# An autoencoder's forward pass on one core: GpSimd loads part of the last two input tiles instead of storing part of two output tiles

## The chip, the cores and the metric

The kernel runs on one core of one Trainium2 chip. The metric is the device time of one execution in microseconds (us), lower is better. The time of a kernel is the median of several runs. One more execution was recorded by the hardware profiler; all rows below are from that one.

## What is computed

```python
x: (1024, 10202) float32     w: (10202, 32) float32     b: (32,) float32
h = sigmoid(x @ w + b)       # (1024, 32)
y = sigmoid(h @ w.T)         # (1024, 10202)
```

x is read once and y is written once, 41.8 MB each. Everything is float32.

## The kernel before

**Tiles and chunks.** The 1024 rows are 8 tiles of 128 rows, one row to a partition. The 10202 columns are 5 chunks of 2048 (the last one overlaps the one ahead of it). `x_sb` and `y_sb` hold two tiles each: tile t lives in the half `t % 2`, called `parity` in the code. So the buffer for tile t+2 comes free when tile t has been read.

**TensorE (PE).** A chunk is 4 rounds of 4 blocks of 128 columns. PE transposes the blocks of a round into PSUM (`turn`, the matmuls at L403), VectorE copies the round to `turned` (L332), and one chunk step later PE multiplies it with `w` and adds it up (`add`, L410). After five chunks `add_quarters` (L418) folds the partial sums, ScalarE makes `h_sb` (L290), and `decode` (L428) multiplies h with the transposed w for one chunk of logits at a time, two groups of which ScalarE turns into `y_sb` by a sigmoid (L277). A step of PE, `chunk_step`, is: transpose chunk c of tile t, add up chunk c-1, decode chunk c-1 of tile t-1. There are 8 x 5 such steps in one order, and after them the last tile is decoded. At the first chunk of each move (c = 0 and c = 3, `MOVES = [0, 3]`) PE waits for the load of x (`x_loaded`).

**Loads of x.** Each tile from 2 on is loaded by SyncE in two DMAs: k = 0 with columns 0 to 6143 (3072 KB, 128 rows of 24,576 bytes) and k = 1 with the other 4058 columns (2029 KB, 128 rows of 16,232 bytes). SyncE waits on `round_turned`, a count of PE's transposed rounds (20 to a tile), and issues the load of tile t+2 when PE has transposed the same columns of tile t (L168). SyncE's DMAs stand in queue q1.

**Stores of y.** ScalarE issues the stores from between its sigmoids (`store`, L259; L250 for the first chunk of tiles 0 and 6), again one of 6144 and one of 4058 columns to a tile. They stand in queue q10.

**GpSimd.** It issues four pairs of DMAs in queue q0 (L215 and L219). `store_rows` stores columns 6144 to 8153 (2010 columns, `WIDE_COLS`) of tiles 3 and 5, first 126 rows and then the last 2. 126 rows are cut evenly over 14 of the core's 16 DMA engines, 9 rows to each. Between them stand small DMAs into a buffer that is never read (`move_few`, 5 + 11 and 6 + 10 rows of 16 bytes), which move the place in the circle of engines at which the next DMA of GpSimd begins. ScalarE's own store of the second part of tiles 3 and 5 is cut to the other 2048 columns.

**What sets the order.** Nothing but these queues and semaphores. A DMA of SyncE or ScalarE has 128 rows, 8 to each of the 16 DMA engines.

Of the kernel before, what the change touches and what calls it, by code (L numbers as in the profile page):

```python
# [5 lines left out]
def rec_autoencoder(nc: bass.Bass, x: bass.AP, w: bass.AP, b: bass.AP, y: bass.AP):  # L6
# [17 lines left out]
    P = 128  # L24
# [18 lines left out]

    WIDE_TILES = [3, 5]
    WIDE_ROWS = 126
    AHEAD = [5, 6]
    BETWEEN = [11, 10]
# [1 line left out]
    HALF = (WIDE_COLS.stop - WIDE_COLS.start) // 2  # L51
    assert WIDE_COLS.start + 2 * HALF == WIDE_COLS.stop and WIDE_ROWS % 14 == 0
    assert all((AHEAD[n] + 14 + BETWEEN[n] + P - WIDE_ROWS) % 16 == 0 for n in range(2))
    assert all(t % 2 for t in WIDE_TILES)

    W_ORDER = [0, CHUNKS - 1, 1, 2, 3]

# [24 lines left out]
    with ctx:  # L82
# [50 lines left out]
        h_ready = sem("h_ready")  # L133
        logits_ready = sem("logits_ready")
        probs_ready = sem("probs_ready")
        wide_stored = [sem(f"wide_stored{n}") for n in range(len(WIDE_TILES))]
        rest_stored = [sem(f"rest_stored{n}") for n in range(len(WIDE_TILES))]
        moved_ahead = [sem(f"moved_ahead{n}") for n in range(len(WIDE_TILES))]
        moved_between = [sem(f"moved_between{n}") for n in range(len(WIDE_TILES))]

# [23 lines left out]
        @block.sync  # L164
        def _(sp):
            def load(t, parity, k):
                cols = move_cols(k)
                sp.dma_start(x_sb[:, parity, cols], x_tiles[t, :, cols]).then_inc(x_loaded[parity * len(MOVES) + k], 16)  # L168

            def load_first(c):  # L170
                cols = slice(c * CHUNK, min(V, (c + 1) * CHUNK))
                sp.dma_start(x_sb[:, 0, cols], x_tiles[0, :, cols]).then_inc(x_there(0, c, x_first), 16)  # L172

            def tile_step(t, parity):
                for k in range(len(MOVES)):
                    sp.wait_ge(round_turned, ROUNDS * t + move_stop(k) * CHUNK_ROUNDS)
                    load(t + 2, parity, k)

            load_first(0)
            load_first(1)  # L180
            sp.dma_start(w_part[:, 0:W_FIRST, :], w_rows[:, 0:W_FIRST, :]).then_inc(w_loaded, 16)  # L181
            load_first(2)
            sp.dma_start(w_part[:, W_FIRST:, :], w_rows[:, W_FIRST:, :]).then_inc(w_more_loaded, 16)  # L183
            sp.dma_start(w_sb[:, CHUNKS - 1, :, :].rearrange("p m d -> p (m d)"), w_end_rows  # L184
                         ).then_inc(w_end_loaded, 16)
            load_first(3)
            load_first(4)
            for chunks in SECOND:
                cols = slice(chunks.start * CHUNK, min(V, chunks.stop * CHUNK))
                sp.dma_start(x_sb[:, 1, cols], x_tiles[1, :, cols]).then_inc(x_there(1, chunks.start, x_second), 16)  # L190
            with sp.Fori(0, (TILES - 2) // 2) as i:
                for e in range(2):
                    tile_step(2 * i + e, e)
            for t in ALONE:
                sp.wait_ge(first_stored[t], 16)
            for each in stored:
                sp.wait_ge(each, 16 * TILES // 2)
            for n in range(len(WIDE_TILES)):
                sp.wait_ge(wide_stored[n], 16)
                sp.wait_ge(rest_stored[n], 16)  # L200
                sp.wait_ge(moved_ahead[n], 16)
                sp.wait_ge(moved_between[n], 16)

        @block.gpsimd
        def _(pool):
            steps = [0]

            def step(ins):
                steps[0] += 1
                ins.then_inc(pool_step, 1)  # L210
                pool.wait_ge(pool_step, steps[0])

            def move_few(rows, col):

                return nc.gpsimd.dma_start(spare[0:rows, col:col + 8].rearrange("p (a b) -> p a b", b=4)[:, :, 0:2],  # L215
                                           x_tiles[0, 0:rows, 0:8].rearrange("p (a b) -> p a b", b=4)[:, :, 0:2])

            def store_rows(t, rows):
                return nc.gpsimd.dma_start(y_tiles[t, rows, WIDE_COLS], y_sb[rows, t % 2, WIDE_COLS],  # L219
                                           max_dma_last_dim=4 * HALF)  # L220

            step(nc.gpsimd.memset(ident[:, :], 0.0))
            nc.gpsimd.affine_select(out=ident[:, :], in_=ident[:, :], compare_op=ALU.not_equal, fill=1.0,  # L223
                                    base=0, pattern=[[-1, P]], channel_multiplier=1).then_inc(ident_ready, 1)
            nc.gpsimd.memset(bias_rows[:, :], 0.0).then_inc(bias_zeroed, 1)
            step(nc.gpsimd.memset(same_d[:, :], 0.0))
            for g in range(G):
                v = same_d[:, :].rearrange("p (g d) -> p g d", d=D)
                ins = nc.gpsimd.affine_select(out=v, in_=v, compare_op=ALU.not_equal, fill=1.0,  # L229
                                              base=-g * D, pattern=[[0, G], [-1, D]], channel_multiplier=1)  # L230
                if g < G - 1:
                    step(ins)
            ins.then_inc(consts_ready, 1)


            for n, t in enumerate(WIDE_TILES):
                move_few(AHEAD[n], 16 * n).then_inc(moved_ahead[n], 16)
                pool.wait_ge(probs_ready, probs_done(t, CHUNKS - 2))
                store_rows(t, slice(0, WIDE_ROWS)).then_inc(wide_stored[n], 16)
                move_few(BETWEEN[n], 16 * n + 8).then_inc(moved_between[n], 16)  # L240
                store_rows(t, slice(WIDE_ROWS, P)).then_inc(rest_stored[n], 16)

        @block.scalar
        def _(act):
            def store(t, parity, c):

                if t in ALONE and c == 0:
                    cols = chunk_cols(0)
                    act.wait_ge(probs_ready, probs_done(t, 0))
                    act.dma_start(y_tiles[t, :, cols], y_sb[:, parity, cols]).then_inc(first_stored[t], 16)  # L250
                for k in range(len(MOVES)):
                    if c + 1 == move_stop(k):
                        cols = move_cols(k)
                        if t in ALONE and cols.start == 0:
                            cols = slice(CHUNK, cols.stop)
                        if t in WIDE_TILES and cols.start == WIDE_COLS.start:
                            cols = slice(WIDE_COLS.stop, cols.stop)
                        act.wait_ge(probs_ready, probs_done(t, c))
                        act.dma_start(y_tiles[t, :, cols], y_sb[:, parity, cols]  # L259
                                      ).then_inc(stored[parity * len(MOVES) + k], 16)  # L260

            def probs(t, parity, c, uses, logits=logit_ps):
                if uses is not None and c in MOVES:
                    act.wait_ge(stored[parity * len(MOVES) + MOVES.index(c)], 16 * uses)
                    if t == 2 and c == 0:
                        act.wait_ge(first_stored[0], 16)
                    if t - 2 in WIDE_TILES and MOVES.index(c) == 1:
                        act.wait_ge(wide_stored[WIDE_TILES.index(t - 2)], 16)
                        act.wait_ge(rest_stored[WIDE_TILES.index(t - 2)], 16)
                act.wait_ge(logits_ready, CHUNKS * t + c + 1)  # L270
                cols = y_sb[:, parity, chunk_cols(c)].rearrange("p (g v) -> p g v", v=BANK)
                per = G // EVACS

                for n, e in enumerate((1, 0) if c == CHUNKS - 1 else (0, 1)):
                    if n and c == CHUNKS - 1:
                        act.wait_ge(probs_ready, probs_done(t, c - 1))
                    nc.scalar.activation(cols[:, e * per:(e + 1) * per, :],  # L277
                                         logits[:, e * per * BANK:(e + 1) * per * BANK].rearrange(
                                             "p (g v) -> p g v", v=BANK),
                                         ACT.Sigmoid).then_inc(probs_ready, 1)  # L280
                    if n == 0 and (uses is not None or c or parity):

                        if c:
                            store(t, parity, c - 1)
                        else:
                            store(t - 1, 1 - parity, CHUNKS - 1)
# [93 lines left out]
        def _(pe):  # L380
# [2 lines left out]

            def turn(t, parity, use, c):

                if c in MOVES:
                    pe.wait_ge(x_loaded[parity * len(MOVES) + MOVES.index(c)], 16 * use)
                elif c in (x_second if parity else x_first):
                    pe.wait_ge((x_second if parity else x_first)[c], 16)
# [114 lines left out]
```

## Time and profile before

| what | value |
|---|---|
| time, median of 3 runs | 208.17 us (206.6 to 208.32) |
| time of the profiled execution | 207.49 us |
| its span, first to last instruction | 205.7 us |
| PE busy | 179.9 us, 87% of the span |
| VectorE / ScalarE / GpSimd busy | 107.1 / 80.9 / 7.2 us |
| bytes moved by DMA | 85.00 MB, 413 GB/s on average over the span |
| mean granted clock of TensorE | 0.955 |

The profiled execution took 1.8 us more than its span. It lies between the fastest and the slowest of the timed runs. "DMA share" below is the mean busy share of the 16 DMA engines; in short stretches it can stand a little over 1, since a packet is counted in the stretch in which it begins.

### The profile page before, as it was taken

How to read it: one execution, taken by the hardware profiler on the slowest of the kernel's cores; microseconds unless marked ns; L12 is line 12 of the kernel's file. 1: busy time of each engine (PE TensorE's matmuls, PEld its weight loads, DVE VectorE, ACT ScalarE, POOL GpSimd, SP SyncE). 2: the span in 40 equal slices, each digit the busy share in tenths (PEclk: the TensorE clock that was granted, in tenths of full speed). 3: DMA queues.
4: the chain of work that ended last, by engine and by line, in shares of the span. 5: the costliest groups of instructions: out<-in, count | busy, mean ns of one | idle time of the engine just before them, and what ended most of it. 6: DMA issues, size and time to landing. Idle time of an engine off the chain costs nothing.

```text
span 205.7 us, 5503 instructions
## 1 busy us (share of the span) xinstructions
PE 179.9 (87%) x2272; PEld 129.9 (63%) x2272; DVE 107.1 (52%) x177; ACT 80.9 (39%) x91; POOL 7.2 (3%) x20
## 2 busy tenths in 40 slices
PE   7884999999999999999999999799996999968200
PEld 6764877677776777767777767577766776712000
DVE  0796996446665556654566545466643564400000
ACT  3000003354533465334553445525333433469800
POOL 5000000000000000000001300000003000000000
PEclk9999999999999999999999999999997999988855
DMA  6999999999999999999999999999999999998896
GB/s 221 421 405 433 438 432 449 380 438 435 418 431 445 420 454 408 421 442 447 420 419 436 430 421 434 410 374 452 435 428 417 418 411 423 387 427 379 363 423 287
DMA packets 6688, 85.00 MB, mean 413 GB/s; under 512 B 920, under 2 KB 920, under 8 KB 1944
## 3 DMA queue, kind: packets, MB, share of 16 engines
q1 hardware_dynamic: 3568, 43.10, 49.8%
q10 hardware_dynamic: 2600, 39.73, 45.5%
q0 software_dynamic: 512, 2.06, 2.8%
q8 instruction: 5, 0.08, 0.2%
q14 instruction: 3, 0.02, 0.0%
HBM read 43.10 MB, written 41.79 MB: 413 GB/s over the span
## 4 chain that ended last, share of the span: by engine, by line
PE 59%; DMA 24%; ACT 5%; issue 3%; DVE 2%; SPq 1%; ACTq 0%; DVEq 0%
PE work_ps L403 29%; DMA x_sb<-in_r_x_dram 24%; PE logit_ps L428 14%; PE work_ps L410 13%; ACT y_sb L277 4%; PE work_ps L418 1%; DVE turned L332 1%; PE work_ps L428 1%; SPq L172 1%; DVE w_cols L342 1%; SPq L184 0%; SPq L183 0%; SPq L181 0%; ACT h_sb L290 0%; DVE quarters L338 0%
## 5 line engine op out<-in xcount | busy, mean ns | idle before, releaser
L332 DVE COPY turned<-work_ps 128x512 f32<-128x512 f32 x160 | 99.5, 683 | 69.2 <-PE work_ps L403 69.0
L403 PEld LDWEIGHTS work_ps<-ident,x_sb 128*128 128x128 f32 x640 | 79.6, 196 | 33.3 <-issue 28.1
L403 PE MATMUL work_ps<-ident,x_sb 128*128 128x128 f32 x640 | 90.6, 291 | 7.2 <-DMA x_sb<-in_r_x_dram 7.0
L277 ACT ACTIVATE y_sb<-logit_ps 128x1024 f32<-128x1024 f32 x74 | 71.7, 1022 | 63.7 <-PE logit_ps L428 63.7
L428 PE MATMUL logit_ps<-w_cols,h_sb 32*128 32x512 f32 x296 | 43.1, 652 | 1.9 <-ACT y_sb L277 1.9
L410 PE MATMUL work_ps<-turned,w_sb 128*32 128x128 f32 x1280 | 43.2, 276 | 0.0
L410 PEld LDWEIGHTS work_ps<-turned,w_sb 128*32 128x32 f32 x1280 | 32.5, 109 | 5.6 <-issue 1.1
L290 ACT ACTIVATE h_sb<-work_ps,bias 128x128 f32<-128x128 f32 x8 | 2.9, 368 | 47.2 <-PE work_ps L418 47.2
L428 PEld LDWEIGHTS logit_ps<-w_cols,h_sb 32*128 32x128 f32 x296 | 11.8, 186 | 11.1 <-issue 6.7
L219 POOL DMA_DIRECT2D out_dram<-y_sb x4 | 2.7, 671 | 149.7 <-ACT y_sb L277 149.7
L418 PEld LDWEIGHTS work_ps<-quarters,same_d 128*128 128x128 f32 x16 | 2.4, 188 | 6.0 <-DVE quarters L338 5.2
L277 ACT ACTIVATE y_sb<-work_ps 128x1024 f32<-128x1024 f32 x6 | 5.9, 1051 | 0.3 <-PE work_ps L428 0.3
L428 PE MATMUL work_ps<-w_cols,h_sb 32*128 32x512 f32 x24 | 4.2, 770 | 1.4 <-ACT y_sb L277 0.9
L342 DVE STREAM_TRANSPOSE w_cols<-w_sb 128x512 f32<-128x512 f32 x5 | 5.2, 1031 | 0.4 <-DMA w_sb<-in_L_rec_w_dram 0.4
L464 PE MATMUL work_ps<-ident 128*128 128x128 f32 x16 | 3.7, 424 | 1.5 <-POOL ident L223 1.5
L418 PE MATMUL work_ps<-quarters,same_d 128*128 128x128 f32 x16 | 3.9, 326 | 0.4 <-DVE quarters L338 0.4
L464 PEld LDWEIGHTS work_ps<-ident 128*128 128x128 f32 x16 | 3.3, 228 | 1.5 <-POOL ident L223 1.5
L338 DVE COPY quarters<-work_ps 128x128 f32<-128x128 f32 x8 | 2.3, 292 | 3.0 <-PE work_ps L410 2.4
L428 PEld LDWEIGHTS work_ps<-w_cols,h_sb 32*128 32x128 f32 x24 | 1.0, 184 | 3.9 <-ACT y_sb L277 3.2
L215 POOL DMA_DIRECT2D spare<-in_r_x_dram x4 | 2.4, 592 | 0.3 <-issue 0.3
L306 ACT ACT_TABLE_LOAD x1 | 1.3, 1283 | 2.7 <-issue 2.7
L229 POOL TENSOR_SCALAR_AFFINE_SELECT same_d<-same_d 128x128 f32<-128x128 f32 x4 | 1.2, 308 | 0.6
(14 smaller groups left out, 2.3 us busy)
## 6 DMA issues: line engine op xcount, KB each, us to landing
x_sb<-in_r_x_dram SPq DMA_DIRECT2D x6, 3072.0 KB, 26.6
out_dram<-y_sb ACTq DMA_DIRECT2D x6, 3072.0 KB, 23.1
x_sb<-in_r_x_dram SPq DMA_DIRECT2D x7, 2029.0 KB, 26.8
out_dram<-y_sb ACTq DMA_DIRECT2D x6, 2029.0 KB, 20.0
x_sb<-in_r_x_dram SPq DMA_DIRECT2D x5, 1024.0 KB, 9.8
out_dram<-y_sb ACTq DMA_DIRECT2D x4, 1024.0 KB, 13.4
out_dram<-y_sb ACTq DMA_DIRECT2D x2, 2048.0 KB, 12.0
x_sb<-in_r_x_dram SPq DMA_DIRECT2D x1, 2048.0 KB, 22.3
```

The source lines that it names most:

```text
L215: return nc.gpsimd.dma_start(spare[0:rows, col:col + 8].rearrange("p (a b) -> p a b", b=4)[:, :, 0:2], x_tiles[0, 0:rows, 0:8].rearrange(" ...
L219: return nc.gpsimd.dma_start(y_tiles[t, rows, WIDE_COLS], y_sb[rows, t % 2, WIDE_COLS], max_dma_last_dim=4 * HALF)
L277: nc.scalar.activation(cols[:, e * per:(e + 1) * per, :], logits[:, e * per * BANK:(e + 1) * per * BANK].rearrange("p (g v) -> p g v", v=B ...
L290: nc.scalar.activation(h_sb[:, parity, :], sum_ps[:, P:2 * P], ACT.Sigmoid, bias=bias[:, 0:1]).then_inc(h_ready, 1)
L332: nc.vector.tensor_copy(turned[:, slot, :], bank[:, :]).then_inc(round_copied, 1)
L338: nc.vector.tensor_copy(quarters[:, :], sum_ps[:, 0:P]).then_inc(quarters_copied, 1)
L342: nc.vector.transpose(w_cols[:, c, :].rearrange("k (i m) -> k m i", i=D), w_sb[:, c, :, :]).then_inc(w_cols_ready, 1)
L403: ins = nc.tensor.transpose(bank[:, j * P:(j + 1) * P], blocks[:, m, :], ident[:, :])
L410: ins = nc.tensor.matmul(sum_ps[j * D:(j + 1) * D, 0:P], w_sb[:, c, r % CHUNK_ROUNDS * ROUND + j, :], turned[:, (parity * ROUNDS + r) % TU ...
L418: nc.tensor.matmul(sum_ps[:, P:2 * P], same_d[:, :], quarters[:, :], start=True, stop=True).then_inc(sum_ready, 1)
L428: ins = nc.tensor.matmul(logits[:, g * BANK:(g + 1) * BANK], h_sb[at, parity, :], w_cols[at, c, :], start=True, stop=True)
L464: nc.tensor.transpose(turn_ps[0][:, 0:P], ident[:, :], ident[:, :])
```

## The change

The same 2010 columns, 6144 to 8153, now go through GpSimd's queue as loads of x for tiles 6 and 7, and no longer as stores of y for tiles 3 and 5. SyncE's k = 1 loads of tiles 6 and 7 are cut to the other 2048 columns, and ScalarE's stores of tiles 3 and 5 are whole again. The number of rows, engines and bytes of GpSimd's DMAs stays as it was. GpSimd issues each when PE has transposed all of the tile two before (`ROUNDS * (t - 1)` rounds: tiles 0 to 4 for tile 6, 0 to 5 for tile 7), which is the count that SyncE waits for ahead of its k = 1 load of the same tile. PE waits for the two semaphores of GpSimd's loads at chunk 3 of tiles 6 and 7, inside a condition on the loop's count. SyncE's loop is written out.

```diff
-    WIDE_TILES = [3, 5]
+    WIDE_TILES = [6, 7]
@@ SyncE
             def load(t, parity, k):
                 cols = move_cols(k)
+                if t in WIDE_TILES and cols.start == WIDE_COLS.start:
+                    cols = slice(WIDE_COLS.stop, cols.stop)
...
-            with sp.Fori(0, (TILES - 2) // 2) as i:
-                for e in range(2):
-                    tile_step(2 * i + e, e)
+            for t in range(TILES - 2):
+                tile_step(t, t % 2)
@@ GpSimd
-            def store_rows(t, rows):
-                return nc.gpsimd.dma_start(y_tiles[t, rows, WIDE_COLS], y_sb[rows, t % 2, WIDE_COLS],
+            def load_rows(t, rows):
+                return nc.gpsimd.dma_start(x_sb[rows, t % 2, WIDE_COLS], x_tiles[t, rows, WIDE_COLS],
                                            max_dma_last_dim=4 * HALF)
...
                 move_few(AHEAD[n], 16 * n).then_inc(moved_ahead[n], 16)
-                pool.wait_ge(probs_ready, probs_done(t, CHUNKS - 2))
-                store_rows(t, slice(0, WIDE_ROWS)).then_inc(wide_stored[n], 16)
+                pool.wait_ge(round_turned, ROUNDS * (t - 1))
+                load_rows(t, slice(0, WIDE_ROWS)).then_inc(wide_loaded[n], 16)
                 move_few(BETWEEN[n], 16 * n + 8).then_inc(moved_between[n], 16)
-                store_rows(t, slice(WIDE_ROWS, P)).then_inc(rest_stored[n], 16)
+                load_rows(t, slice(WIDE_ROWS, P)).then_inc(rest_loaded[n], 16)
@@ ScalarE, store
-                        if t in WIDE_TILES and cols.start == WIDE_COLS.start:
-                            cols = slice(WIDE_COLS.stop, cols.stop)
@@ ScalarE, probs
-                    if t - 2 in WIDE_TILES and MOVES.index(c) == 1:
-                        act.wait_ge(wide_stored[WIDE_TILES.index(t - 2)], 16)
-                        act.wait_ge(rest_stored[WIDE_TILES.index(t - 2)], 16)
@@ TensorE, turn
+                if c in MOVES and c > 0:
+                    with pe.If(use > TILES // 2 - 1):
+                        pe.wait_ge(wide_loaded[parity], 16)
+                        pe.wait_ge(rest_loaded[parity], 16)
```

On GpSimd, in the last part of its program, this stood before (L215 are the small DMAs, L219 the wide ones; `128x...` is partitions by elements):

```order
L215 DMA spare<-in_r_x_dram 5x2x2
L219 DMA out_dram<-y_sb 126x2x1005
L215 DMA spare<-in_r_x_dram 11x2x2
L219 DMA out_dram<-y_sb 2x2x1005
L215 DMA spare<-in_r_x_dram 6x2x2
L219 DMA out_dram<-y_sb 126x2x1005
```

And this stands there now:

```order
L214 DMA spare<-in_r_x_dram 5x2x2
L218 DMA x_sb<-in_r_x_dram 126x2x1005
L214 DMA spare<-in_r_x_dram 11x2x2
L218 DMA x_sb<-in_r_x_dram 2x2x1005
L214 DMA spare<-in_r_x_dram 6x2x2
L218 DMA x_sb<-in_r_x_dram 126x2x1005
```

The sequence is the same; only source and destination of the wide ones changed.

On SyncE, the end of its program is now, without a loop, tiles 5, 6 and 7 in two loads each:

```order
L170 DMA x_sb<-in_r_x_dram 128x6144
L170 DMA x_sb<-in_r_x_dram 128x4058
L170 DMA x_sb<-in_r_x_dram 128x6144
L170 DMA x_sb<-in_r_x_dram 128x2048
L170 DMA x_sb<-in_r_x_dram 128x6144
L170 DMA x_sb<-in_r_x_dram 128x2048
```

Before, every second one of them had 4058 elements. The rows of tiles 6 and 7 became shorter, and their number is the same.

On PE, between the decoding of a chunk and the transposes of chunk 3 of an even tile, before:

```order
L425 ISA
L428 MATMUL logit_ps<-w_cols,h_sb 128x512 x4
L458 UNCONDITIONAL_BRANCH
L382 REGISTER_ALU
L403 MATMUL work_ps<-ident,x_sb 128x128 x4
```

and now:

```order
L423 ISA
L426 MATMUL logit_ps<-w_cols,h_sb 128x512 x4
L456 UNCONDITIONAL_BRANCH
L381 COMPARE_AND_BRANCH
L381 UNCONDITIONAL_BRANCH
L376 REGISTER_ALU
L401 MATMUL work_ps<-ident,x_sb 128x128 x4
```

Two branch instructions came in ahead of the transposes. The same two stand there in the odd tiles.

## Rows read from the trace of the kernel before

**Rows 1.** DMA queues of the whole span: packets, MB, share of 16 engines' time.

```profile
q1 hardware_dynamic: 3568, 43.10, 49.8%
q10 hardware_dynamic: 2600, 39.73, 45.5%
q0 software_dynamic: 512, 2.06, 2.8%
```

**Rows 2.** Chain of work that ended last, in order of time: start, length, what.

```profile
121.30 34.75 DMA x_sb<-in_r_x_dram
...
156.28 3.63 PE work_ps L403 x16
...
191.82 2.91 ACT y_sb L277 x3
```

**Rows 3.** Waits between 130 and 160 us: in total, times, longest.

```profile
PE work_ps L403 <- DMA x_sb<-in_r_x_dram: 3.0, 2, 2.0
```

**Rows 4.** Timeline: start, length, engine, instructions [idle before them and its releaser].

```profile
132.73 2.29 PE L403 MATMUL work_ps<-ident,x_sb 128*128 128x128 f32 x16 [1.08 <-DMA x_sb<-in_r_x_dram]
...
145.79 2.22 PE L403 MATMUL work_ps<-ident,x_sb 128*128 128x128 f32 x16
...
156.28 3.63 PE L403 MATMUL work_ps<-ident,x_sb 128*128 128x128 f32 x16 [1.97 <-DMA x_sb<-in_r_x_dram]
...
194.76 0.34 ACTq L259 DMA_DIRECT2D out_dram<-y_sb  x1
```

**Rows 5.** Loads by SyncE, k=0 of tiles 4, 5, 6, 7: issue, then time to landing.

```profile
L168 SPq DMA_DIRECT2D x_sb<-in_r_x_dram x1: 333/333/333, 56.7 to 56.7; - x1
DMA to landing us min/median/max: 25.0/25.0/25.0
...
L168 SPq DMA_DIRECT2D x_sb<-in_r_x_dram x1: 332/332/332, 78.2 to 78.2; - x1
DMA to landing us min/median/max: 27.7/27.7/27.7
...
L168 SPq DMA_DIRECT2D x_sb<-in_r_x_dram x1: 333/333/333, 99.8 to 99.8; - x1
DMA to landing us min/median/max: 32.8/32.8/32.8
...
L168 SPq DMA_DIRECT2D x_sb<-in_r_x_dram x1: 332/332/332, 121.3 to 121.3; - x1
DMA to landing us min/median/max: 34.8/34.8/34.8
```

**Rows 6.** Loads by SyncE, k=1 of tiles 6 and 7: issue, then time to landing.

```profile
L168 SPq DMA_DIRECT2D x_sb<-in_r_x_dram x1: 333/333/333, 108.2 to 108.2; - x1
DMA to landing us min/median/max: 34.5/34.5/34.5
...
L168 SPq DMA_DIRECT2D x_sb<-in_r_x_dram x1: 333/333/333, 129.7 to 129.7; - x1
```

**Rows 7.** GpSimd's first wide store, and all its small DMAs from tile 3 on.

```profile
L219 POOL DMA_DIRECT2D out_dram<-y_sb x1: 771/771/771, 112.5 to 112.5; - x1
...
DMA to landing us min/median/max: 24.0/24.0/24.0
...
spare<-in_r_x_dram POOLq DMA_DIRECT2D x1, 0.2 KB, 24.8
spare<-in_r_x_dram POOLq DMA_DIRECT2D x1, 0.1 KB, 27.4
spare<-in_r_x_dram POOLq DMA_DIRECT2D x1, 0.2 KB, 17.5
```

**Rows 8.** Stretches: length, busy PE, PEld, DVE, ACT, POOL, clock, DMA share, GB/s.

```profile
152.00:160.00 8.00, 6.03 (x67) 4.60 (x69) 3.33 (x6) 2.03 (x3) 1.90 (x3) 0.79 1.01 431
184.00:192.00 8.00, 6.38 (x40) 1.46 (x32) 0.00 (x0) 7.72 (x10) 0.00 (x0) 0.81 0.85 358
```

**Rows 9.** ScalarE's last store (issued at 194.8): time to landing.

```profile
DMA to landing us min/median/max: 10.2/10.2/10.2
```

More of the change, by code:

```diff
@@ L53, in rec_autoencoder @@
     assert all((AHEAD[n] + 14 + BETWEEN[n] + P - WIDE_ROWS) % 16 == 0 for n in range(2))
-    assert all(t % 2 for t in WIDE_TILES)
+    assert WIDE_TILES == [TILES - 2, TILES - 1]
     W_ORDER = [0, CHUNKS - 1, 1, 2, 3]
@@ L135, in rec_autoencoder @@
         probs_ready = sem("probs_ready")
-        wide_stored = [sem(f"wide_stored{n}") for n in range(len(WIDE_TILES))]
-        rest_stored = [sem(f"rest_stored{n}") for n in range(len(WIDE_TILES))]
+        wide_loaded = [sem(f"wide_loaded{n}") for n in range(len(WIDE_TILES))]
+        rest_loaded = [sem(f"rest_loaded{n}") for n in range(len(WIDE_TILES))]
         moved_ahead = [sem(f"moved_ahead{n}") for n in range(len(WIDE_TILES))]
@@ L198, in _ @@
             for n in range(len(WIDE_TILES)):
-                sp.wait_ge(wide_stored[n], 16)
-                sp.wait_ge(rest_stored[n], 16)
                 sp.wait_ge(moved_ahead[n], 16)
```

## The prediction, made before the changed kernel was run

> **What bounds the kernel now.** I read the queues first. The three queues take 49.8 + 45.5 + 2.8 = 98% of the time of the 16 DMA engines [rows 1]: the engines have work almost from the first to the last microsecond. Then the chain of waits. PE is the other thing that is nearly always busy, and the chain that ended last goes through PE, apart from one long piece: the load of tile 7's first part, issued at 121.30 and 34.75 us on its way [rows 2]. It lands at 156.05 and PE starts on it at 156.28. That is the only place late in the kernel where a DMA holds PE for long: of the 3.0 us that PE waited for x between 130 and 160, this is 2.0 and the other is tile 6's first part with 1.08 [rows 3, 4]. After 156.28 the chain has no more waits for a DMA until the last sigmoid is done at 194.73 [rows 2]; its store is issued at 194.76 and lands 10.2 us later, at 205.0 [rows 4, 9].
>
> So the end hangs on tile 7's first part in this way: its landing, then 38.5 us of computing (156.28 to 194.76), then a last store. Does the store's own landing hide a shift? In the stretch 184 to 192 the DMA share is only 0.85 [rows 8]: the queues run dry there and wait for ScalarE. What PE and ScalarE do later than now, the last stores do later too, one for one. The other way round it does not hold: what they do earlier can be used by the DMA engines only up to the idle time that is there, 0.15 x 8 = 1.2 us.
>
> **How the queues share an engine.** This decides the case, and the profile shows it indirectly. GpSimd's wide store of tile 3 has 9 rows of 8,040 bytes on each of its engines. At full rate that is little: q1 moved 43.10 MB in 49.8% of 16 x 205.7 us, which is 26.3 KB per us of one engine, so 9 rows are 9 x 0.31 = 2.8 us. It took 24.0 us to land, and a transfer of 0.2 KB behind it in the same queue took 24.8 us [rows 7]. The two other queues were full then, with rows of 24,576 bytes (0.93 us each). If an engine takes one row from each queue in turn, a turn is 0.93 + 0.93 + 0.36 = 2.2 us, and nine turns are 20 us, plus the 4 us that remain for the start. For the small transfer behind the second wide store the time is 17.5 us [rows 7]; there the rows of the others are of 16,232 bytes (0.62 us) for the most part, a turn is 1.6 us, and nine are 14.4, again plus some 3. So I take it that the engines share by rows, not by bytes. The price of a row in q0 is 2.8% of 16 x 205.7 = 92 us, divided by the 256 rows of its two wide transfers: 0.36 us [rows 1].
>
> A test of this on the loads [rows 5]. From tile 4 to tile 5 the time to landing of the first part grew by 2.7 us (25.0 to 27.7), with q0 empty; the loads fall behind a little with every tile. For tile 6 I then expect 27.7 + 2.7, plus some 8 of the 10 rows of q0 that stand on an engine (9 and one of the last two): 8 x 0.36 = 2.9, together 33.3; it took 32.8. For tile 7 there are another 2.7 us of falling behind, the remaining 2 rows of q0 (+0.7), and the store of tile 3 that is cut to 8 rows of 8,192 bytes, each 8,040 bytes or 0.31 us shorter, with which the loads alternate (-2.4): 33.3 + 1.0 = 34.3; it took 34.8. Both steps are right within 0.5 us.
>
> **The change part by part.** *GpSimd's load of tile 6* is issued at 108.2, where SyncE issues its k = 1 load on the same count [rows 6], and so 4.3 us earlier than the store of tile 3 at 112.5 [rows 7]. Two more turns of q0 then fit in ahead of tile 6's first part: 10 rows and not 8, +0.7 us. It lands at 133.3 in place of 132.6, PE starts tile 6 0.7 us later.
>
> *GpSimd's load of tile 7* is issued at 129.7 [rows 6], and not at 156.7 as the second store. Its 10 rows stand on the engines from about 134 on, when the turns are short, and all 10 get through before tile 7's first part. Together 20 rows of q0 are now ahead of that part, before 10: +10 x 0.36 = +3.6 us.
>
> *SyncE's k = 1 load of tile 6* stands directly ahead of tile 7's first part in q1. Its 8 rows per engine are 0.31 us shorter each: -2.4 us. This is what the change takes away from the path. *ScalarE's store of tile 3* is whole again, 8 rows that alternate with these: +2.4 us. The two cancel, since the number of turns stays the same: a column cut makes rows shorter, not fewer. Sum: +3.6 us at the engine that has ten rows. An engine of the fourteen that has no share in the last two rows has 18 for 9, +3.2. An engine that is left out of one of the two transfers has nine fewer ahead of it and is delayed little, but the landing waits for the last engine of the sixteen. I take +3.3 us: tile 7's first part lands at 159.4. The ends are +2.2 (two fewer rows ahead of it, and 0.5 us of the error seen in the test) and +4.2 (the same error upward).
>
> *PE.* It was ready for tile 7 at 156.28 - 1.97 = 154.3, will be at 155.0, and waits 4.5 us where it waited 2.0. Its first 16 transposes took 3.63 us after the wait against 2.22 in an ordinary step [rows 4], and the granted clock of that stretch is 0.79 [rows 8], so part of it ran at the lower of the two levels. I keep this loss of 1.4 us as it is; a longer wait is no reason for a second one, since what follows is dense. If the 1.8 us ahead of tile 6 now bring such a loss as well, it lies ahead of the 4.5 us wait and is hidden there.
>
> *Edits at nothing.* The new waits at chunk 3: SyncE's part of tile 6 landed at 142.7 [rows 6] where PE came at 145.79 [rows 4], and GpSimd's, issued from 108.2 on, land by about 134 at some 25 us each. Queued behind the waiting PE would be everything, but 12 us of cover is there. For tile 7 they are issued at 129.7 and needed 13 us after its start (132.73 to 145.79 in tile 6), at about 173. The two branches per tile on PE run ahead in its sequencer; such conditions stand in every step of the even tiles. If they showed they would cost some 0.1 us each, at 8 places. ScalarE loses two waits that were long satisfied. SyncE's written-out loop issues at the same counts. Stores: the output buffers for tiles 6 and 7 come free at about the same times, with many us to spare.
>
> So the last store moves by +3.3 us. Against the profiled execution: 207.49 + 3.3 = 210.8. This execution is 0.7 below the median of the timed runs, so for the median 208.17 + 3.3 = 211.5 us, +1.6%. No difference under 1% can be told from no change here.
>
> **The rivals.** *A, the bytes are the same, so is the time.* 85.00 MB through 16 engines that are 98% busy; whichever queue they stand in, the end is where the bytes end. For it: the share. Against it: the dip to 0.85 at 184 to 192, which shows that a later tile 7 is not absorbed. It gives 208.2, from 207.2 to 210.2 with part of the delay. The Trainium skill says the same in "DMA: Bandwidth & Descriptors", section "Issuing engines are not separate DMA queues": DMAs of any issuer end on the same 16 engines and interleave, and issuing from several saves issue time alone. By that rule the time would be 208.2; the trace agrees on the interleaving, but by rows, which makes the order of landings depend on the queue.
>
> *B, the third queue serves the loads.* If the engines share by bytes or in larger pieces, loads with two queues of three get more, stores less. Tile 6's second part in q1 is then 8 x 8,040 bytes shorter, 2.4 us of engine time or 4.8 at half share, and tile 7's first part lands ahead of 154.3. PE's wait of 2.0 and its slow start of 1.4 go, 3.4 us. What is late next are the DMA engines themselves, with 1.2 us to give: 208.2 - 1.2 = 207.0; if their idle time elsewhere gives way too, 208.2 - 3.4 = 204.8. For it: it is the one path that the change shortens. Against it: the test above. It decides when the delay by q0's ten rows is under 2.4 us.
>
> *C, slower by more.* Stores whole and 20 rows of q0 lower the rate (GpSimd's rows cost 0.36 against 0.31), tile 6 starts so late that its own slow start is no longer hidden, or PE loses a second stretch of clock after the long wait: +3.3 + 1.4 and up, 212.9 to 214.5.
>
> *D, the wide loads hold PE at chunk 3.* It needs a load that is 37 us on its way where 24.0 was seen. I give it no chance of its own.
>
> **How the numbers follow.** Forecast 0.56 (210.3 to 212.4), A 0.17, B 0.15 (of which 0.06 below 206.1), C 0.12. Slower by over 1% (above 210.25): 0.56 + 0.12, less 0.03 for the lower edge of the forecast, 0.65. Faster by over 1%: 0.06. Within: 0.29. The range goes from 206.9, which takes in A and the upper half of B, to 213.2, which takes in the nearer part of C.
>
> **What the profile after would show.** Tile 7's first part: 38 us to landing, for 34.8; tile 6's about 33.5. PE's wait ahead of tile 7 near 4.5 us, no wait at chunk 3. GpSimd's first wide load 22 to 25 us to landing. The last store issued near 198. The DMA share at 184 to 192 below 0.85. I am wrong if tile 7's first part lands no later than 156: then the sharing is not by rows, or the last engine is one that is spared.

## The result, and the profile after

| what | before | after |
|---|---|---|
| time, median of 13 runs each | 207.34 us (206.46 to 209.23) | 210.45 us (209.63 to 212.81) |
| ratio to before | | 1.0163, 95% interval 1.0137 to 1.0188 |
| profiled execution / its span | 207.49 / 205.7 us | 210.55 / 208.7 us |
| DMA over the span | 85.00 MB, 413 GB/s | 85.00 MB, 407 GB/s |
| landing of tile 7's first part | 156.05 | 159.06 |
| ScalarE's last store issued | 194.76 | 198.12 |

The change makes the kernel slower by 1.6%. The medians differ by 3.1 us, the two profiled executions by 3.1 us. The ratio goes by executions in the fast state alone, which leaves out one of the 13 after, of 212.81 us.

The chain of the changed kernel in order of time, the piece that answers to the load in [rows 2] and what follows on it:

```profile
122.16 36.90 DMA x_sb<-in_r_x_dram
159.06 0.23 issue
159.29 3.68 PE work_ps L401 x16
162.97 1.77 PE work_ps L408 x32
```

The load is 2.1 us longer on its way than before and was issued 0.9 us later (PE's start differed by that much between executions, see the last experiment). PE's waits in the timeline, which answer to [rows 4], and ScalarE's last store:

```profile
133.00 2.30 PE L401 MATMUL work_ps<-ident,x_sb 128*128 128x128 f32 x16 [0.33 <-DMA x_sb<-in_r_x_dram]
...
159.29 3.68 PE L401 MATMUL work_ps<-ident,x_sb 128*128 128x128 f32 x16 [4.71 <-DMA x_sb<-in_r_x_dram]
162.90 1.84 PE L408 MATMUL work_ps<-turned,w_sb 128*32 128x128 f32 x32
...
198.12 0.34 ACTq L256 DMA_DIRECT2D out_dram<-y_sb  x1
```

The 4.71 us ahead of tile 7 stand where there were 1.97, and the last store is issued 3.36 us later. SyncE's first parts of tiles 6 and 7, then GpSimd's two wide loads, each with its time to landing; they answer to [rows 5, 7]:

```profile
L170 SPq DMA_DIRECT2D x_sb<-in_r_x_dram x1: 328/328/328, 100.6 to 100.6; - x1
DMA to landing us min/median/max: 32.2/32.2/32.2
...
L170 SPq DMA_DIRECT2D x_sb<-in_r_x_dram x1: 328/328/328, 122.2 to 122.2; - x1
DMA to landing us min/median/max: 36.9/36.9/36.9
...
L218 POOL DMA_DIRECT2D x_sb<-in_r_x_dram x1: 771/771/771, 109.4 to 109.4; - x1
DMA to landing us min/median/max: 23.3/23.3/23.3
...
L218 POOL DMA_DIRECT2D x_sb<-in_r_x_dram x1: 776/776/776, 130.9 to 130.9; - x1
DMA to landing us min/median/max: 25.9/25.9/25.9
```

Last, stretches of both kernels with the columns of [rows 8]. After:

```profile
114.00:130.00 16.00, 16.00 (x207) 11.44 (x197) 9.01 (x16) 7.57 (x9) 0.00 (x0) 1.00 1.00 395
138.00:150.00 12.00, 12.00 (x167) 8.76 (x165) 7.45 (x12) 5.91 (x7) 0.00 (x0) 1.00 1.01 390
152.00:160.00 8.00, 3.29 (x48) 2.15 (x48) 1.53 (x3) 2.31 (x3) 0.00 (x0) 0.86 1.00 417
160.00:168.00 8.00, 8.00 (x72) 6.37 (x71) 4.26 (x7) 1.73 (x3) 0.00 (x0) 0.72 1.01 429
176.00:184.00 8.00, 8.00 (x134) 5.54 (x132) 4.22 (x7) 3.37 (x4) 0.00 (x0) 1.00 0.77 322
184.00:192.00 8.00, 5.01 (x38) 1.57 (x34) 0.29 (x1) 6.35 (x9) 0.00 (x0) 1.00 0.93 393
```

Before:

```profile
114.00:130.00 16.00, 16.00 (x212) 11.91 (x210) 9.35 (x16) 8.01 (x9) 0.95 (x2) 1.00 1.02 435
138.00:150.00 12.00, 12.00 (x164) 8.49 (x163) 7.45 (x12) 5.63 (x6) 0.00 (x0) 1.00 1.03 436
```

Two things are to be seen. The idle time of the DMA engines grew: 0.23 x 8 + 0.07 x 8 = 2.4 us from 176 to 192, where there were 1.2. And in the two stretches in which GpSimd's loads run, the engines are as busy as before and move 395 and 390 GB/s in place of 435 and 436. That second point was not in the forecast, which took the rate as unchanged.

### The profile page after: what moved, and what is told of

The parts are those of the page before. It is cut to its first block, busy times and chain, and to the rows that moved or that the text cites. A ratio compares the mean times of both kernels' runs of the same rounds, so it can differ in the third digit from the quotient of the medians.

```text
span 208.7 us, 5466 instructions
## 1 busy us (share of the span) xinstructions
PE 181.0 (87%) x2272; PEld 132.3 (63%) x2272; DVE 107.4 (51%) x177; ACT 80.8 (39%) x91; POOL 7.2 (3%) x20
## 4 chain that ended last, share of the span: by engine, by line
PE 59%; DMA 24%; ACT 5%; issue 2%; DVE 2%; SPq 1%; DVEq 0%; ACTq 0%
PE work_ps L401 30%; DMA x_sb<-in_r_x_dram 24%; PE logit_ps L426 14%; PE work_ps L408 14%; ACT y_sb L271 5%; PE work_ps L416 1%; DVE turned L326 1%; DVE w_cols L336 1%; SPq L174 1%; SPq L186 0%; SPq L185 0%; SPq L183 0%; ACT h_sb L284 0%; DVE quarters L332 0%; DVE bias L360 0%
## 5 line engine op out<-in xcount | busy, mean ns | idle before, releaser
L401 PEld LDWEIGHTS work_ps<-ident,x_sb 128*128 128x128 f32 x640 | 81.6, 197 | 34.2 <-issue 29.6
L401 PE MATMUL work_ps<-ident,x_sb 128*128 128x128 f32 x640 | 92.5, 296 | 8.4 <-DMA x_sb<-in_r_x_dram 8.2
L426 PE MATMUL logit_ps<-w_cols,h_sb 32*128 32x512 f32 x296 | 42.2, 640 | 2.4 <-ACT y_sb L271 2.4
L408 PE MATMUL work_ps<-turned,w_sb 128*32 128x128 f32 x1280 | 44.0, 279 | 0.0
L408 PEld LDWEIGHTS work_ps<-turned,w_sb 128*32 128x32 f32 x1280 | 33.1, 111 | 5.9 <-issue 1.3
L218 POOL DMA_DIRECT2D x_sb<-in_r_x_dram x4 | 2.7, 671 | 123.9 <-PE work_ps L401 123.9
L426 PE MATMUL work_ps<-w_cols,h_sb 32*128 32x512 f32 x24 | 3.4, 638 | 1.9 <-ACT y_sb L271 1.4
```

Of the source, the lines that this page charges most:

```text
L218: return nc.gpsimd.dma_start(x_sb[rows, t % 2, WIDE_COLS], x_tiles[t, rows, WIDE_COLS], max_dma_last_dim=4 * HALF)
L401: ins = nc.tensor.transpose(bank[:, j * P:(j + 1) * P], blocks[:, m, :], ident[:, :])
L408: ins = nc.tensor.matmul(sum_ps[j * D:(j + 1) * D, 0:P], w_sb[:, c, r % CHUNK_ROUNDS * ROUND + j, :], turned[:, (parity * ROUNDS + r) % TU ...
L426: ins = nc.tensor.matmul(logits[:, g * BANK:(g + 1) * BANK], h_sb[at, parity, :], w_cols[at, c, :], start=True, stop=True)
```

## The experiments

Two theories stood against each other: *turns* (an engine takes one row of each queue in turn, so the length and number of the rows decide who gets on) and *bytes* (the same bytes on the same engines take the same time).

**Nothing on GpSimd's queue.** SyncE loads tiles 6 and 7 whole, ScalarE stores everything whole.

```diff
-            for n, t in enumerate(WIDE_TILES):
+            for n, t in [(WIDE_TILES.index(t), t) for t in WIDE_USED]:   # WIDE_USED = []
```

> The changed kernel with nothing on GpSimd's queue: SyncE loads tiles 6 and 7 whole, ScalarE stores all whole. By the theory of turns (an engine takes one row from each queue in turn): against the changed kernel 20 rows of q0 at 0.36 us are no longer ahead of tile 7's first part (-7.2) and tile 6's second part has its 8 long rows again (+2.4): it lands at about 154.3 in place of 159.1, tile 6's first part at 129.7 with no wait ahead of tile 6. PE's wait ahead of tile 7 falls from 4.7 to about 1. Time about 3 us below the changed kernel, a ratio to the kernel before of 0.99 to 1.00. By the theory of bytes (only the sum of bytes counts) the landing of tile 7's first part stays at 159 and the time with it.

Measured: 1.0105 (1.0069 to 1.0140). Tile 7's first part landed at 154.43, 154.3 was expected by turns; tile 6's at 130.2.

```profile
154.66 2.30 PE L402 MATMUL work_ps<-ident,x_sb 128*128 128x128 f32 x16 [1.64 <-DMA x_sb<-in_r_x_dram]
```

PE did gain, its last store was issued at 191.4, 3.4 us ahead of the kernel before. But the time is 1% above it, so the expected time was missed. Where the gain went is seen at that last store's landing and in the stretch ahead of it:

```profile
DMA to landing us min/median/max: 15.4/15.4/15.4
...
203.00:206.00 3.00, 0.00 (x0) 0.00 (x0) 0.00 (x0) 0.00 (x0) 0.00 (x0) 0.50 0.06 27
```

A share of 0.06 is one engine of sixteen: fifteen had finished, and one worked on, for some 4 us in all. In the kernel before, the share from 202 to 204 is 0.93 and the last store lands 10.2 us after its issue [rows 9]. So taking GpSimd's wide transfers away costs something that the profile's mean hides. The likely reading is that each of them leaves two engines out, which evens out the sixteen; no run kept such transfers and spread them over all sixteen, so this is argued and not shown. There are two limits near each other, the landing of tile 7's first part and the last engine's own work.

**Only tile 6, and only tile 7, through GpSimd** (`WIDE_USED = [6]` and `[7]`, with PE's new wait for that tile alone).

> Only tile 6's 2010 columns go through GpSimd, SyncE loads tile 7 whole. Turns: 10 rows of q0 fewer ahead of tile 7's first part than in the changed kernel, -3.6 us: it lands at about 155.5, PE waits about 1 us, ratio to the kernel before 0.993 to 1.003. Bytes: the same as the kernel with only tile 7 on GpSimd, since both move 2010 columns of one tile.

> Only tile 7's 2010 columns go through GpSimd, SyncE loads tile 6 whole. Turns: against the changed kernel 10 rows of q0 fewer (-3.6) but tile 6's second part is long again (+2.4): tile 7's first part lands at about 157.9, PE waits 3.5 us ahead of tile 7 and nothing ahead of tile 6, ratio to the kernel before 1.006 to 1.012, so 2.4 us later than with only tile 6. Bytes: the same time as with only tile 6.

Measured: 1.0050 (1.0013 to 1.0086) with tile 6, landing at 154.6; 1.0101 (1.0070 to 1.0132) with tile 7, landing at 158.25. Expected by turns were 155.5 and 157.9. Bytes asked for equal times; the same 2010 columns of one tile cost 3.6 us more in the landing when they are tile 7's, and the medians of the two kernels are 208.25 and 209.36 us. But the pair does not test turns alone, since the rate differs as well. The rates show in which stretch each load was. With tile 6 alone:

```profile
114.00:130.00 16.00, 16.00 (x210) 11.45 (x202) 9.02 (x16) 7.43 (x9) 0.00 (x0) 1.00 1.00 402
138.00:150.00 12.00, 12.00 (x166) 8.67 (x164) 7.46 (x12) 5.82 (x7) 0.00 (x0) 1.00 1.01 432
```

and with tile 7 alone:

```profile
114.00:130.00 16.00, 16.00 (x201) 11.58 (x194) 9.02 (x16) 7.82 (x9) 0.00 (x0) 1.00 1.00 428
138.00:150.00 12.00, 12.00 (x164) 8.47 (x163) 7.17 (x12) 5.48 (x7) 0.00 (x0) 1.00 1.02 374
```

The rate falls to 402 and 374 in the stretch in which a load of GpSimd runs, and stays at 428 and 432 where none does. With GpSimd's store in 114 to 130, the kernel before has 435.

**The same transfers, GpSimd's load of tile 7 issued later.**

```diff
-                pool.wait_ge(round_turned, ROUNDS * (t - 1))
+                pool.wait_ge(round_turned, ROUNDS * (t - 1) + (3 * CHUNK_ROUNDS if t == TILES - 1 else 0))
```

> The changed kernel, with GpSimd's load of tile 7 issued 12 rounds later, when PE has transposed chunk 2 of tile 6 (144.0 in place of 130.9). Same bytes, queues and engines, only the order differs. Turns: some 6 of its 10 rows fall behind tile 7's first part, -2.2 us: lands at about 156.9, PE waits 2.5 us, ratio to the kernel before about 1.003; no wait at chunk 3 of tile 7. Bytes: no difference from the changed kernel (1.016).

Measured: 1.0063 (1.0037 to 1.0089), where bytes expected 1.016 and turns about 1.003. The later issue, with the same bytes, takes away more than half of the loss. Part of that is the rate again: with the load out of the way it is 438 GB/s from 138 to 150, where the changed kernel has 390. And the profile did not look as I expected. Tile 7's first part landed at 157.8 (156.9 was expected) and PE did not wait for it; it waited 3.9 us ahead of tile 6, whose first part landed at 135.1.

**Shorter rows in the loads.** The kernel before, with tile 7's first part loaded in two DMAs.

```diff
+                if t == TILES - 1 and k == 0:
+                    half = slice(0, cols.stop // 2)
+                    sp.dma_start(x_sb[:, parity, half], x_tiles[t, :, half]).then_inc(x_half, 16)
+                    cols = slice(cols.stop // 2, cols.stop)
```

PE waits for both DMAs, and SyncE's loop is written out as in the changed kernel.

> The kernel before, with one edit: SyncE loads tile 7's first part in two DMAs of 3072 columns, one right behind the other, in place of one of 6144. Same bytes, same queue, but 16 rows of 12,288 bytes to an engine in place of 8 of 24,576. Turns: 8 more turns, in each of which a row of the stores goes by (two of 0.93 us and six of 0.62): +5.6 us, so the part lands at about 161.7 in place of 156.1, PE waits some 7.5 us ahead of tile 7, ratio to the kernel before 1.02 to 1.03. Bytes (each queue gets its share by bytes): nothing changes, 0.998 to 1.002.

Measured: 1.0240 (1.0180 to 1.0300). The second DMA's issue and its time to landing:

```profile
L173 SPq DMA_DIRECT2D x_sb<-in_r_x_dram x1: 854/854/854, 121.3 to 121.3; - x1
DMA to landing us min/median/max: 39.2/39.2/39.2
```

It lands at 160.5, 4.4 us later than before, with the same bytes in the same queue. Bytes expected no change. Of the 5.6 us expected by turns, 4.4 came. The rate between 100 us and the landing is 426 GB/s, that of the kernel before (425), so this test has nothing but the order in it.

**Shorter rows in the stores.** The kernel before, with tile 4's first part stored in two DMAs.

```diff
-    ALONE = [0, TILES - 2]
+    ALONE = [0, TILES - 4, TILES - 2]
```

> The kernel before, with one edit on the other side: ScalarE stores tile 4's first part as a DMA of chunk 0 (rows of 8,192 bytes) and one of chunks 1 and 2 (16,384 bytes), as it does for tiles 0 and 6. Same bytes. Turns: about 5 rows of 24,576 bytes that alternate with tile 7's first part become rows of 8,192, -0.62 us each: -3.1, it lands at about 153.0, PE does not wait for it and loses no clock, its last store is issued at about 191.4 in place of 194.8. The DMA engines have about 1 us to give, so the time falls by 0 to 1.2 us: ratio 0.994 to 1.000. Bytes: no change in the landing, ratio 1.000.

Measured: 0.9998 (0.9974 to 1.0022). The load of tile 7's first part, issue and time to landing:

```profile
L168 SPq DMA_DIRECT2D x_sb<-in_r_x_dram x1: 333/333/333, 121.2 to 121.2; - x1
DMA to landing us min/median/max: 30.1/30.1/30.1
```

It landed at 151.3 and not at 156.1, 4.8 us earlier where 3.1 were expected, although nothing about the loads was touched and the rate up to the landing stayed at 426 GB/s; PE never waited for it, and the last store was issued at 190.9. That store took 13.5 us to land. PE's gain of 3.9 us ends in the DMA engines, and the time is that of the kernel before. This is the edge named in the prediction: the engines have little to give.

**GpSimd's stores at other tiles**, and both edits together.

```diff
-    WIDE_TILES = [3, 5]
+    WIDE_TILES = [5, 6]
```

> The kernel before with GpSimd's two wide stores moved from tiles 3 and 5 to tiles 5 and 6. Turns: no row of q0 is ahead of tile 7's first part (-3.6) and tile 3's store is long (+2.4): it lands at about 154.5, PE waits 1 to 2 us, the last store is issued near 191.5. The two engines that each wide store spares are still relieved, only later, so the last engine should not stand out as in the kernel with nothing on GpSimd's queue (206.8 against 202.6 of the next): end of the last store 204.0 to 205.0, ratio 0.993 to 1.001. If the relief by GpSimd's transfers did not matter, it would be like that kernel, 1.010.

> Both edits: wide stores of tiles 5 and 6, and tile 4's first part stored in two DMAs. Turns: tile 7's first part lands at 151 to 152, PE never waits for it; the last store is issued at 190 to 191; the end is set by the DMA engines alone, 204 to 205: ratio 0.992 to 1.000.

Measured: 1.0040 (1.0012 to 1.0068) and 1.0035 (1.0006 to 1.0065). Tile 7's first part landed at 152.5 and 151.9, by turns it was expected at 154.5 and 151 to 152, and PE waited in neither. The last store was issued at 191.0 in both and took 15.4 and 14.7 us to land, against 10.2 in the kernel before: the end lies in the DMA engines again, and wide stores of tiles 5 and 6 even it out less well than those of tiles 3 and 5. Both medians lie above the expected ranges, which ended at 1.001 and 1.000. No version here beats the kernel before.

**The changed kernel with tile 4's shorter stores**, without and with the later load of tile 7.

> The changed kernel with tile 4's first part stored in two DMAs (rows of 8,192 and 16,384 bytes in place of 24,576). If the whole loss of the change is the late landing of tile 7's first part: the whole store of tile 3 now keeps queue q10 until about 152, so only some 4 turns before the landing get 0.62 us shorter, -2.5: it lands at about 156.6, PE waits 2 us, ratio to the kernel before 1.001 to 1.006. If half or more of the loss is something else that the change brought (GpSimd's loads as such, PE's branches, the written-out loop), 1.009 or more.

> The same, and GpSimd's load of tile 7 is issued 12 rounds later. Both shorten the way of tile 7's first part: it lands at 154 to 155, PE waits less than 1 us, the last store is issued at 191 to 192 and the DMA engines set the end: ratio to the kernel before 0.998 to 1.002, all of the change's loss gone with all of its transfers still in place. If something else costs, 1.005 or more.

Measured: 1.0121 (1.0090 to 1.0151) and 1.0084 (1.0058 to 1.0110). Both are above what I expected if everything hung on tile 7's first part; its landing was at 157.7 and 153.7. In the first of the two:

```profile
L170 SPq DMA_DIRECT2D x_sb<-in_r_x_dram x1: 328/328/328, 99.4 to 99.4; - x1
DMA to landing us min/median/max: 35.7/35.7/35.7
...
135.17 3.67 PE L404 MATMUL work_ps<-ident,x_sb 128*128 128x128 f32 x16 [3.78 <-DMA x_sb<-in_r_x_dram]
```

PE waits 3.78 us and starts slowly ahead of tile 6, and then no longer ahead of tile 7. The theory that the landing of tile 7's first part alone carries the loss falls: GpSimd's load of tile 6 can do to tile 6's first part what both do to tile 7's.

**Without GpSimd's load of tile 6**, the load of tile 7 late, tile 4's stores shorter.

> The changed kernel without GpSimd's load of tile 6, with its load of tile 7 issued 12 rounds later and tile 4's first part stored in two DMAs. The last two kernels kept 0.8 to 1.2% of the loss, and their profiles show where: not ahead of tile 7 but ahead of tile 6, where PE waited 3.7 to 3.8 us beside GpSimd's load of tile 6. If both loads of GpSimd cost in this way and nothing else does, tile 6's first part now lands at 128 to 130 and tile 7's at 151 to 154, PE waits for neither (under 0.3 us each), and what is left is the last DMA engine, as in the kernel with only tile 6 on GpSimd (1.005): ratio to the kernel before 1.000 to 1.006. If PE's branches, the written-out loop or another part of the change cost, PE is late without a wait for x and the ratio is 1.008 or more. Total rate between 138 and 150 us: about 430 GB/s, since no load of GpSimd runs then; 374 to 390 where one did.

Measured: 1.0055 (1.0029 to 1.0080). Tile 6's first part landed at 128.1, tile 7's at 152.0, PE waited for neither. The last store was issued at 190.9:

```profile
DMA to landing us min/median/max: 14.9/14.9/14.9
...
138.00:150.00 12.00, 12.00 (x165) 8.47 (x163) 7.45 (x12) 5.60 (x6) 1.90 (x3) 1.00 0.99 420
```

The branches of that tile, the written-out loop and a load through GpSimd are still in this kernel, and PE is on time. GpSimd's load, issued at 144.1, is in the last 6 us of that stretch, so its 420 GB/s and the 406 of the next, 150 to 158, are its doing as far as the record shows; there it stands beside short rows of SyncE. What is left of the loss, 0.55%, is not PE's but in the DMA engines, as in the kernel with tile 6 alone (1.0050): from 202 to 204 us the share is 0.17 and 0.18 in the two, so that most engines are done, where the kernel before has 0.93.

**The changed kernel once more.**

> The changed kernel once more, for one profile. In the profiles so far PE began the steady part about 1 us earlier in some (SyncE's load of tile 6 at 99.4) and later in others (100.6), with the same kernel text up to there. The three kernels with GpSimd's load of tile 6 and an early start had that tile's first part landing at 135.0 and PE waiting 3.7 to 3.9 us ahead of tile 6; the two with a late start had it at 132.8 and a wait of 0.3 or less. If the start decides which of the two waits PE has, this profile shows one of these pairs, and in both the last store is issued 2.5 us or more later than in the kernel before (194.8). The rate between 114 and 130 us is 380 to 400 GB/s either way.

One execution, 210.07 us. It had the late start (SyncE's load of tile 6 at 100.6), no wait ahead of tile 6, 5.02 us ahead of tile 7, and 405 GB/s between 114 and 130; the last store was issued at 197.6. That fits the pair, but the early start of the changed kernel itself was not caught in a profile. For it the other pair is inferred from three kernels: the one with the late load, whose text is the same up to tile 6, and the two that also store tile 4 in shorter rows. In its early executions the loss may thus lie ahead of tile 6.

## Why the prediction was right, and where its steps were off

*What bounds the kernel* held in both profiles of the changed kernel: the end moved with tile 7's start. In the first the landing came 3.0 us later, the last store 3.4.

*Sharing by rows* held in the two tests that have nothing else in them. Twice the rows made a load 4.4 us slower; shorter rows in the opposing store (a third and two thirds of the length) made it 4.8 us faster. The packets show it directly. Between 100 us and the landing of tile 7's first part, before and after:

```profile
DMA packets 1557, 23.83 MB, mean 425 GB/s; under 512 B 272, under 2 KB 272, under 8 KB 400
q1 hardware_dynamic: 646, 11.47, 48.0%
q10 hardware_dynamic: 653, 11.31, 47.5%
...
DMA packets 1748, 24.13 MB, mean 409 GB/s; under 512 B 346, under 2 KB 346, under 8 KB 601
q10 hardware_dynamic: 646, 12.13, 48.8%
q1 hardware_dynamic: 643, 9.93, 43.4%
```

SyncE's q1 and ScalarE's q10 keep pace in packets, 646 to 653 and 643 to 646, while their bytes drift apart. (The packets in the trace have the sizes of the rows; those of a few bytes between the transfers are counted too.) The Trainium skill, "DMA: Bandwidth & Descriptors", section "Queues, rings and completion order", has the engines go round the queues packet by packet, with several descriptors to a typical packet. The trace agrees on the round; in it a packet is one row, up to 24,576 bytes long, and no run shows how many descriptors are in one. Rival A, the time of the bytes, is excluded by the load in two DMAs: the same bytes, 2.4% slower.

*The sum* said +3.3 us at tile 7's landing and 3.0 came, but that the two are so near is luck in good part. A term that the forecast had at nothing is the largest. That term is the fall of the rate beside GpSimd's loads. From the two stretches it is (435 - 395) / 435 x 16 = 1.5 us and (436 - 390) / 436 x 12 = 1.3 us. Against it stands that the kernel before has a slow stretch at the end of its own wide store, 381 GB/s from 130 to 138 where the changed one has 413: some 0.6 us. That leaves 2.2 us for the rate.

The bytes say the same. Up to the landing the changed kernel moved 24.13 MB after the first 100 us, the kernel before 23.83. The 0.30 MB more are 0.7 us at 425 GB/s; this is all that came from turns. The other 2.3 us are the rate, 409 for 425. In the second profile of the changed kernel it is 24.27 MB at 412 GB/s, 1.0 us from turns and 1.9 from the rate. The same working gives the load in two DMAs 25.75 MB and the shorter stores 21.86, +4.5 and -4.6 us, where +4.4 and -4.8 were measured at an unchanged rate.

So the step that was mis-sized most is the sum of the turns, +3.3 us, which gave 0.7 to 1.0 (counted over all sixteen engines, while a landing waits for the last). One part is the price of a row in q0, 0.36 us: by q0's share after the change, 2.4% of 16 x 208.7 us for 256 rows, it is 0.31, so ten rows are 3.1 us and not 3.6. Another is that SyncE's queue was ahead at 100 us, with 30.45 MB done for 30.16, since the stores began later in that execution; 0.29 MB are 0.7 us by themselves, and more with the rows that alternate with them (an estimate). The rest I did not settle.

*Tile 6* was predicted to land at 133.3 and landed at 132.9; the predicted wait of 1.8 us was 0.33, since PE itself was 0.9 us later in this execution. The other way to lose, a wait of 3.8 us and a slow start there, was put among what makes it worse in rival C, as hidden or additional. In three of the kernels that load tile 6 through GpSimd (the late load, and both with tile 4's shorter stores) it takes the place of the wait ahead of tile 7.

*The clock.* I expected the same loss as before after the wait. The first 16 transposes took 3.68 us as before, but the next 32 matmuls also ran slowly, 1.84 us against 1.08, and the granted clock from 160 to 168 is 0.72: +0.8 us. It was given back at the end, where the clock from 184 to 192 is 1.00 and was 0.81 [rows 8]. From PE's start on tile 7 to the last store it took 38.8 us, before 38.5.

*The waits at chunk 3* cost nothing, as predicted: GpSimd's loads were 23.3 and 25.9 us on their way. *The DMA share* between 184 and 192 rose to 0.93 and did not fall below 0.85 as I wrote; the idle time is there, but ahead of it, with 0.77 from 176 to 184.

*Rival B* had the right limit, the engines' spare time, and no loads that came earlier. *Rival C* named a lower rate as a cause, though by the price of GpSimd's rows; these stayed at 0.31 us, and it was SyncE's long rows that took longer (last section).

## What to carry to other kernels

When several queues feed the same busy DMA engines, look at the rows of the transfers that compete, and not only at the bytes: a queue with long rows takes the engine from one with short rows, and cutting a transfer by columns takes bytes from it but no turns. A third queue for a part of the loads delayed the load that the compute engine needs next, here more by the lower rate of all queues than by its turns; issued later, it cost less. When a sum comes out right, check its terms one by one against the profile: here two errors of about 2 us each cancelled. Before a gain on PE is believed, ask how much idle time the DMA engines have to give, and whether one of them is later than the rest: the mean share does not show it, the last store's time to landing does.

## What the runs showed of the hardware that was not expected

Loads issued by GpSimd beside long rows of SyncE and stores of ScalarE lowered the rate of all three together from between 425 and 438 GB/s to between 374 and 405, with the engines still busy all the time. It was seen in each of the kernels with such a load running through 114 to 130 or 138 to 150, and in none without. A store by GpSimd left the rate at 435 from 114 to 130, but its last rows stand in a slow stretch too, 381 GB/s from 130 to 138.

The time went into SyncE's rows. From 138 to 150, before and after:

```profile
q1 hardware_dynamic: 155, 3.23, 63.3%
q10 hardware_dynamic: 161, 1.99, 38.8%
...
q1 hardware_dynamic: 107, 2.33, 52.8%
q10 hardware_dynamic: 106, 1.59, 32.7%
```

With 16 engines and 12 us, 24,576 bytes of q1 took 0.633 x 192 / 3.23 x 0.0246 = 0.92 us before and, by the same working, 1.07 after, 16% more; in q10 it is 0.92 and 0.97. Behind the late loads, where SyncE's rows are of 8,192 bytes, the rate was 406 to 433. Whether it takes GpSimd as the issuer, or any second queue of loads beside long rows would do, was not tried.

With nothing on GpSimd's queue, one engine of sixteen ended some 4 us after the rest (a share of 0.06 from 203 to 206 us).
